# A post-norm decoder layer with a selective scan: a ring of three product buffers, and a new order of pieces

## What was changed

`dbu` becomes a ring of three buffers, indexed by the running step. On GpSimd the second half of `dt` is made in step 2 (was 3) and the second half of `u` in step 3 (was 4). In the table of pieces `atr` goes ahead of `gate1`, `wo` ahead of `qT`, `pv0` ahead of `ffn`, and `x2tr` takes bank 7 instead of 4. On ScalarE, the copy of `atr` goes ahead of the tanh of `gate1` in step 5, the first `decay` moves from step 8 to 7, and the copy of `x2tr` from step 9 to 10. On VectorE, the pieces of stage U go ahead of those of stage T, `silu` of `conv0` moves to the end of step 15, behind the C product, and the third norm's statistics move from step 14 to step 13. Some weights that serve only at the start (`fT`, `f_aux`, `bv_cols`) move into the buffer `pr`.

```diff
@@ -60,6 +60,8 @@
 
     NST = 3
 
+    NDB = 3
+
 
 
 
...
@@ -70,13 +72,13 @@
         [("outp", 7, "T"), ("pt6", 5, "U"), ("pt7", 6, "U")],
         [("conv1", 4, "A")],
         [("pv3", 6, "U"), ("gate0", 5, "S"), ("x1tr", 7, "T")],
-        [("ssp", 4, "A"), ("gate1", 6, "S"), ("atr", 7, "U")],
-        [("qT", 5, "T"), ("wo", 7, "U"), ("dt0", 4, "A")],
+        [("ssp", 4, "A"), ("atr", 7, "U"), ("gate1", 6, "S")],
+        [("wo", 7, "U"), ("qT", 5, "T"), ("dt0", 4, "A")],
         [("sc0", 5, "T"), ("dt1", 7, "A")],
         [("v", 4, "T")],
-        [("y0", 3, "S"), ("pt0", 5, "T"), ("pt1", 6, "T"), ("x2tr", 4, "U")],
+        [("y0", 3, "S"), ("pt0", 5, "T"), ("pt1", 6, "T"), ("x2tr", 7, "U")],
         [("ctr", 4, "S"), ("sc2", 5, "T")],
-        [("ffn", 7, "U"), ("pv0", 4, "T")],
+        [("pv0", 4, "T"), ("ffn", 7, "U")],
         [("pt2", 5, "T"), ("pt3", 6, "T")],
         [("xtr", 7, "B"), ("kT", 4, "S"), ("sc4", 5, "T")],
         [("pv1", 4, "T"), ("conv0-", 7, "B")],
...
@@ -191,7 +192,7 @@
         u_rep = sb("u_rep", [P, NG, R])
         b_rep = sb("b_rep", [P, NQ, R])
         c_rep = sb("c_rep", [P, 2, R])
-        dbu = sb("dbu", [P, 2, 2 * R])
+        dbu = sb("dbu", [P, NDB, 2 * R])
         st = sb("st", [P, 2 * NST, 2 * R])
 
         brow, brest = st[0:SSP, 2 * NST - 1, 0:R], st[0:SSP, 2 * NST - 1, R:2 * R]
...
@@ -754,7 +756,6 @@
                         softplus_in(0)
                     if m == 7:
                         softplus_in(1)
-                    if m == 8:
                         decay(0)
                     if m == 9:
                         logarithm(0)
...
@@ -843,7 +844,7 @@
                         copy("atr", attT[:, :])
                     if m == 7:
                         normalise(1, k - 2, r[:, 1, :, :], x2, x2_ready)
-                    if m == 9:
+                    if m == 10:
                         copy("x2tr", attT[:, :])
                     if m == 11:
                         tanh_ffn()
...
@@ -864,10 +865,12 @@
                         exp_da(m)
                     if "V" in kk and m == 0:
                         third_norm(k - 3)
-                    if "S" in kk:
+                    if "S" in kk and m != 5:
                         pieces_s(m)
                     if "U" in kk:
                         pieces_u(m)
+                    if "S" in kk and m == 5:
+                        pieces_s(m)
                     if "T" in kk:
                         pieces_t(m)
                     if "A" in kk:
...
@@ -1018,7 +1021,7 @@
                         if c == 0:
                             dve.wait_ge(dbu_ready, k * STEPS + n + 1)
                         V.tensor_tensor_scan(st[:, states(k, n), c * R:(c + 1) * R], da[:, c, :],
-                                             dbu[:, n % 2, c * R:(c + 1) * R], 0.0, ALU.mult, ALU.add).then_inc(scanned, 1)
+                                             dbu[:, (k * STEPS + n) % NDB, c * R:(c + 1) * R], 0.0, ALU.mult, ALU.add).then_inc(scanned, 1)
 
                 def times_c(n):
                     dve.wait_ge(scanned, (k * STEPS + n + 1) * 2)
...
@@ -1078,7 +1081,7 @@
                     third_norm()
 
 
-                def first_b(n):
+                def second_b(n):
                     if n == 15:
                         dve.wait_ge(th_ready[0], k + 3)
                         silu("conv0", h[:, par, 0, :], th[:, 0, :])
...
@@ -1104,6 +1107,8 @@
                     if n == 0:
                         divide(2, step, k)
                         pair_max(3, k)
+                    if n == 13:
+                        third_norm()
                     if n == 3:
                         divide(3, step, k)
 
...
@@ -1125,8 +1130,6 @@
                         subtract_max(3, k)
                     if n == 5:
                         second_norm()
-                    if n == 14:
-                        third_norm()
 
                 if k == G:
                     end_t()
...
@@ -1140,14 +1143,12 @@
                         attention_weights()
                     if "S" in kk:
                         scan(n)
+                    if "U" in kk:
+                        first_u(n)
                     if "T" in kk:
                         first_t(n)
-                    if "U" in kk:
-                        first_u(n)
                     if "A" in kk:
                         first_a(n)
-                    if "B" in kk:
-                        first_b(n)
                     if "S" in kk:
                         first_s(n)
                     if "S" in kk and not by_pool(n):
...
@@ -1156,6 +1157,8 @@
                         second_t(n)
                     if "U" in kk:
                         second_u(n)
+                    if "B" in kk:
+                        second_b(n)
                     if "S" in kk:
                         second_s(n)
 
...
@@ -1201,8 +1204,8 @@
                         pool.wait_ge(u_loaded[half], (group + 1) * N4 * 16)
                     if half == 0 and n % 2 == 0:
                         pool.wait_ge(b_loaded[q], (group + 1) * N4 * 16)
-                    wait(pool, scanned, (group * STEPS + n - 1) * 2)
-                    Q.tensor_tensor(dbu[:, n % 2, :].rearrange("p (c r) -> p c r", c=2), u_rep[:, first:first + 2, :],
+                    wait(pool, scanned, (group * STEPS + n + 1 - NDB) * 2)
+                    Q.tensor_tensor(dbu[:, (group * STEPS + n) % NDB, :].rearrange("p (c r) -> p c r", c=2), u_rep[:, first:first + 2, :],
                                     b_rep[:, q, :].unsqueeze(1).to_broadcast([P, 2, R]), ALU.mult).then_inc(dbu_ready, 1)
 
                 def times_c(n):
...
@@ -1247,9 +1250,9 @@
                         inverse_deviation(0, k - 1)
                     if "U" in kk and n == 6:
                         inverse_deviation(1, k - 2)
+                    if "S" in kk and n == 2:
+                        step_size(1, k)
                     if "S" in kk and n == 3:
-                        step_size(1, k)
-                    if "S" in kk and n == 4:
                         step_input(1, k)
                     if "A" in kk and n == 10:
                         step_size(0, k + 1)
```

More of the change, by code:

```diff
@@ L167, in decoder_layer @@
         w_out = sb("w_out", [P, NH2, D])
-        wT = sb("wT", [P, 6, D])
-        w_ffn = sb("w_ffn", [P, 2, D])
+        wT = sb("wT", [P, 4, D])
+        w_ffn = sb("w_ffn", [P, D])
         bq = sb("bq", [P, 1])
@@ L172, in decoder_layer @@
         bv = sb("bv", [P, 1])
-        bv_cols = sb("bv_cols", [P, P])
         x_in = sb("x_in", [P, NP, D])
@@ L214, in decoder_layer @@
         wraw = pr[:, 0, :, :].rearrange("p a (i d) -> p (a i) d", d=D)
+        fT, f_aux, bv_cols = pr[:, 1, 0, 0:2 * D].rearrange("p (i d) -> p i d", d=D), pr[:, 1, 1, 0:D], pr[:, 1, 1, D:2 * D]
         prT = sb("prT", [P, 3, R])
@@ L422, in attention_weights @@
                 pe.wait_ge(bv_ready, 1)
-                mm(ps[:, 5, 2 * D:3 * D], bv_cols[:, :], wT[:, 3, :], start=True, stop=True)
-                mm(ps[:, 6, 0:D], wT[:, 5, :], wraw[:, 6, :], start=True, stop=True).then_inc(pe_const, 1)
+                mm(ps[:, 5, 2 * D:3 * D], bv_cols, wT[:, 3, :], start=True, stop=True)
+                mm(ps[:, 6, 0:D], fT[:, 1, :], wraw[:, 6, :], start=True, stop=True).then_inc(pe_const, 1)
                 pe.wait_ge(act_const, 7)
-                mm(ps[:, 7, 0:D], wT[:, 4, :], w_ffn[:, 0, :], start=True, stop=True).then_inc(pe_const, 1)
+                mm(ps[:, 7, 0:D], fT[:, 0, :], f_aux, start=True, stop=True).then_inc(pe_const, 1)
                 pe.wait_ge(act_const, ACT_CONSTS)
@@ L606, in piece @@
                         wait_read("x2tr")
-                        rows_times(bank, attT, w_ffn[:, 1, :], CH + D)
+                        rows_times(bank, attT, w_ffn[:, :], CH + D)
                 def products_of(pair, group):
@@ L662, in attention_weights @@
                 act.wait_ge(pe_const, 1)
-                A(wT[:, 0:4, :], ps[:, 4, :].rearrange("p (i d) -> p i d", i=4), ACT.Copy).then_inc(act_const, 1)
-                A(wT[:, 4:6, :], ps[:, 5, 0:2 * D].rearrange("p (i d) -> p i d", i=2), ACT.Copy).then_inc(act_const, 1)
+                A(wT[:, :, :], ps[:, 4, :].rearrange("p (i d) -> p i d", i=4), ACT.Copy).then_inc(act_const, 1)
+                A(fT, ps[:, 5, 0:2 * D].rearrange("p (i d) -> p i d", i=2), ACT.Copy).then_inc(act_const, 1)
                 act.wait_ge(pe_const, 2)
-                A(w_ffn[:, 0, :], ps[:, 6, 0:D], ACT.Copy).then_inc(act_const, 1)
+                A(f_aux, ps[:, 6, 0:D], ACT.Copy).then_inc(act_const, 1)
                 A(w_in[:, CH:2 * CH], w_in[:, CH:2 * CH], ACT.Copy, scale=0.5).then_inc(act_const, 1)
@@ L670, in attention_weights @@
                 act.wait_ge(pe_const, 3)
-                A(w_ffn[:, 1, :], ps[:, 7, 0:D], ACT.Copy).then_inc(act_const, 1)
+                A(w_ffn[:, :], ps[:, 7, 0:D], ACT.Copy).then_inc(act_const, 1)
```

(2 more changed lines are left out.)

## The computation

```python
# 1. selective scan: 256 channels, 16 states, convolution over 4 positions
raw, gate = split(x @ W_in);  h = silu(conv(raw) + conv_b)
ts, B, C = split(h @ W_x);    dt = softplus(ts @ W_dt + b_dt)
dA = exp(dt[..., None] * A);  dBu = dt[..., None] * B[:, :, None, :] * h[..., None]
state = dA * state + dBu                  # over the 64 positions
y = (state * C).sum(states) + h * D
x = norm(x + (y * silu(gate)) @ W_out)
# 2. cross attention: 16 heads of 8 channels; q from x, k and v from ctx, a key mask
x = norm(x + softmax(q @ k.T / sqrt(8), mask) @ v @ Wo + bo)
# 3. feed-forward part: three 128 x 128 weights, no activation between them
x = norm(x + tanh(x @ W @ aux1 @ aux2 + bias))
```

## The kernel as it stood

| | us |
|---|---|
| median of 3 runs (lowest, highest) | 1254.1 (1246.98, 1254.3) |
| the profiled execution's own time | 1251.65 |
| its span in the profile | 1249.7 |
| VectorE (DVE) busy | 1088.9 (87%) |
| GpSimd (POOL) busy | 999.9 (80%) |
| TensorE (PE) busy | 938.9 (75%) |
| ScalarE (ACT) busy | 785.3 (63%) |
| dbu products, line 1205, GpSimd, 256 of them | 602.6, 2.360 each |
| scans, line 1020, VectorE, 512 of them | 594.9, 1.204 each |
| exponentials, line 699, ScalarE, 512 of them | 343.5, 0.682 each |

### Profiler output for the unedited kernel

The page is one execution under the profiler, slowest core; times in us unless marked ns, Lnnn a source line. Parts: engine busy times, 40 slices in busy tenths (PEclk is TensorE's granted clock), DMA queues, the critical chain, the costliest instruction groups (busy, mean ns, idle before and its releaser), DMA issues. The chain is left out here.

```text
span 1249.7 us, 18892 instructions
## 1 busy us (share of the span) xinstructions
PE 938.9 (75%) x6380; PEld 446.7 (36%) x6380; DVE 1088.9 (87%) x1530; ACT 785.3 (63%) x1307; POOL 999.9 (80%) x636
## 2 busy tenths in 40 slices
PE   5556688787778977777887878777887777777673
PEld 2212143343333433333343334332443333334343
DVE  3577899999998998999999999999899999989962
ACT  2454565758576675857667585766767575665643
POOL 1569788897979789797979979797988979798912
PEclk9677889888989888898998988899898989878897
DMA  3546454444646434454644445465534445454000
GB/s 94 135 104 150 114 138 97 113 98 107 147 113 152 103 98 101 109 145 111 153 111 112 103 111 126 104 157 116 129 96 117 110 101 146 113 136 109 19 18 18
DMA packets 124881, 138.36 MB, mean 111 GB/s; under 512 B 34449, under 2 KB 68722, under 8 KB 124786
## 3 DMA queue, kind: packets, MB, share of 16 engines
q1 hardware_dynamic: 124786, 137.17, 46.2%
HBM read 110.89 MB, written 22.02 MB: 106 GB/s over the span
## 5 line engine op out<-in xcount | busy, mean ns | idle before, releaser
L1205 POOL TENSOR_TENSOR dbu<-u_rep,b_rep 128x1024 f32<-128x1024 f32 x256 | 602.6, 2360 | 139.1 <-DMA u_rep<-u_rows 83.9
L1020 DVE TENSOR_TENSOR_SCAN st<-ps,dbu 128x512 f32<-128x512 f32 x512 | 594.9, 1204 | 56.7 <-POOL dbu L1205 31.9
L699 ACT ACTIVATE ps<-dt_rep,a_rep 128x504 f32<-128x504 f32 x512 | 343.5, 682 | 200.8 <-DVE st L1020 195.6
L510 PE MATMUL ps<-st,ysel 128*32 128x512 f32 x1024 | 156.6, 688 | 143.9 <-DVE st L1027 86.5
L1215 POOL TENSOR_TENSOR st<-st,c_rep 128x1024 f32<-128x1024 f32 x96 | 226.5, 2360 | 0.0
L1027 DVE TENSOR_TENSOR st<-st,ps 128x1024 f32<-128x1024 f32 x160 | 194.3, 1214 | 7.4 <-PE ps L629 6.0
L532 PE MATMUL ps<-xTp,w_conv 128*128 128x512 f32 x256 | 135.4, 657 | 0.0
L713 ACT ACTIVATE pr<-pr 128x1024 f32<-128x1024 f32 x64 | 67.6, 1056 | 98.0 <-DVE pr L996 98.0
L480 PE MATMUL ps<-ident,pr 128*128 128x128 f32 x512 | 82.8, 315 | 35.0 <-ACT pr L713 34.0
L629 PE MATMUL ps<-ssp,selc 96*128 96x512 f32 x160 | 90.1, 646 | 25.0 <-DVE st L1027 25.0
L480 PEld LDWEIGHTS ps<-ident,pr 128*128 128x128 f32 x512 | 67.0, 162 | 84.2 <-issue 83.3
(11 more groups left out here) (126 smaller groups left out, 1257.4 us busy)
## 6 DMA issues: line engine op xcount, KB each, us to landing
dt_rep<-dt_rows SPq DMA_DIRECT2D x128, 256.0 KB, 4.4
u_rep<-u_rows SPq DMA_DIRECT2D x128, 256.0 KB, 7.4
b_rep<-bc_rows SPq DMA_DIRECT2D x256, 64.0 KB, 4.2
c_rep<-bc_rows SPq DMA_DIRECT2D x192, 64.0 KB, 7.3
dt_rows<-dt SPq DMA_DIRECT2D x32, 256.0 KB, 2.1
u_rows<-u SPq DMA_DIRECT2D x32, 256.0 KB, 2.0
x_in<-in_x_dram SPq DMA_DIRECT2D x16, 256.0 KB, 3.7
ctx_in<-in_ctx_dram SPq DMA_DIRECT2D x16, 256.0 KB, 3.0
```

The source lines that it names most:

```text
L510: last = mm(ps[j * C32:(j + 1) * C32, Y_BANK, :], ysel[:, :], st[:, states(group, n), c * R:(c + 1) * R], start=False, stop=q == NQ - 1, s ...
L699: A(batches(da[:, c, :])[:, :, 1:], batches(dt_rep[:, first + c, :])[:, :, 1:], ACT.Exp, scale=a_rep[:, first + c, q:q + 1]).then_inc(exp_ ...
L1020: V.tensor_tensor_scan(st[:, states(k, n), c * R:(c + 1) * R], da[:, c, :], dbu[:, n % 2, c * R:(c + 1) * R], 0.0, ALU.mult, ALU.add).then ...
L1205: Q.tensor_tensor(dbu[:, n % 2, :].rearrange("p (c r) -> p c r", c=2), u_rep[:, first:first + 2, :], b_rep[:, q, :].unsqueeze(1).to_broadc ...
```

## Measured

The kernel now needs 3.1% less time.

The changed kernel took 1213.64 us (median of 4 runs, 1211.91 to 1215.11), the kernel before 1254.2 us beside it. The ratio is 0.9691, with a 95% interval of 0.9656 to 0.9726: 3.1% faster, 39 us by the ratio (41 by the two medians).

The account below looks back on a forecast made before the run. The prediction took VectorE to set the pace, with only its waits to be won back. Gains of 16, 2 and 6 us less 4 lost made 20 us, from 1254 to 1234 us, range 1210 to 1255.

Parts of the forecast that it names:

- VectorE sets the pace, and only its waits can be won: Steady part: VectorE busy 132.52 of 140 us, GpSimd 122.49; only VectorE's own waits, some 7.5 us there, can be won.
- The third buffer's effect on GpSimd: GpSimd makes products one scan sooner: most of its 55.3 us waiting goes; C products start at scan end, not 2.4 us later.
- Half of the 31.9 us in which scans waited for a product, 16 us: Scans' waits for dbu products: the third buffer wins half; part is the start, where the ring can't help.
- A quarter of the 23.3 us in which scans waited for exponentials, 6 us: Scans' waits for exponentials: earlier products releasing states and ScalarE's new order together win 6 us.
- Sum: 16 + 2 + 6 - 4: Whole kernel: dbu waits 16, earlier dt and u 2, exponentials 6, less 4 for gates, making 20 us gained.
- The two large terms: Scans' waits on VectorE: 16 us won from waits for dbu products and 6 us from waits for exponentials.
- only the last group's 2 us: u_rep's load starts about 2 us sooner; of GpSimd's 83.9 us waiting, only this lies on the path ending last.
- 4 us lost: Second gate behind the attention transposes on TensorE and their ScalarE copy: about 0.3 us in each of 16 groups.
- The rival outcome of 1270 us from the reordered pieces: VectorE's queue: gates, queries, feed-forward rows delayed about 1.5 us a group, eating the ring's gain; slower by over 1%: 0.11.

## Looking back

### Why the prediction was right in direction and in its range, and half the size

The forecast was 1234 us, 20 us less than before, with 1210 to 1255 us as the range; measured were 1213.64 us, 39 us less by the ratio of 0.9691 (interval 0.9656 to 0.9726).

**The main cause.** Two engines in turn set the pace within an iteration, and the change shortened both of their paths. One is VectorE's queue of scans, held up once an iteration for 1.75 us by an exponential that stood behind a blocked copy on ScalarE. The other is GpSimd's queue, which ran without a gap for 33 us of each 72 us iteration (33.10 of 33.33 us busy, VectorE 30.27), and which with two product buffers (`dbu`) began that stretch with a product that had to wait for a scan's buffer. With the third buffer alone the kernel took 0.9937 of the time, with the later copy of x2 alone 0.9986, with both 0.9803, with the whole change 0.9691. With all of the change but the third buffer, it took 1246.73 us (0.9971), and the scans' waits for products stood at 47.0 us instead of 19.4. So most of the gain hangs on the third buffer: 33 of the 41 us between the medians go with it, though alone it brings 9 (1241.92 us beside 1251.27).

**VectorE sets the pace, and only its waits can be won: right.** Its busy time stayed at 1088.8 us, and its idle time fell by 39.5 us, the whole difference of the spans. But it was half the truth, because the average hid the second engine. GpSimd was 80% busy over the span and 99% in the stretch that counted.

**The third buffer's effect on GpSimd: right.** The forecast had GpSimd's 55.3 us of waiting for scans ahead of its products go for the most part (5.6 us are left), and its `C` product start when the scan ends instead of a product later; after the change the `C` product at 638.65 us starts at the scan's end, its neighbour's `dbu` product already made.

**Half of the 31.9 us in which scans waited for a product, 16 us: about right as a row, wrong as a price.** The row fell by 12.5 us. What the third buffer is worth is not that row, however, since the row shows only by how much GpSimd was the later of two. Alone it brought 9 us; beside the later copy it brought 21 (1248.83 to 1228.3), and beside the rest of the change 33. Once the other wait is gone and the buffers are still two, the row grows to 50.6 us (kernel before, later copy alone).

**"A quarter of the 23.3 us in which scans waited for exponentials, 6 us": this is the term that was mis-sized.** Nearly all of it went; 3.5 us are left, none above 0.7. Of the 23.3 us, 22.6 were one event: about 1.75 us before the same scan in each of 13 iterations, with the same thing ahead of it on ScalarE, a copy that waited about 1.10 us for TensorE's transposes of x2. The change moves this copy by a step, with its bank and one piece of TensorE's order. With these put back, the kernel took 1235.38 us (0.9894), 22 us more. The forecast put part of its term down to earlier products, but with the third buffer alone these waits stayed (13 times, 22.7 us, between 200 and 1100 us). The timeline around one such wait shows the copy; the forecast took a share of the total instead.

**"Sum: 16 + 2 + 6 - 4": the adding failed too.** The two large terms are not independent. The later copy was worth 2 us with two product buffers, 14 with three (1241.92 to 1228.3), and 22 in the changed kernel.

**dt and u a step earlier, "only the last group's 2 us": too little.** With them put back, the median was 1220.19 us, about 7 us more, and none of it was lost in the steady part, where an iteration took 69.72 and 69.69 us. By one trace of each, the last groups gave 3.7 us and the first ones 3.3 us. The forecast had left out the first ones, where the pipeline fills; that no product is in stock there would explain it, but was not tested. GpSimd's wait for `u_rep` halved (65.8 to 32.0 us) at no gain in between.

**The new order of the pieces, "4 us lost" for the gates: not borne out.** The waits for a gate's tanh were 8.0 us before and 9.5 after, but the rise does not come from the order: with the third buffer and the later copy they were 11.9 us under the old order and 11.9 under the new. The new order as a whole, which the forecast priced by this loss alone, brought about 8 us (1228.3 to 1220.19 us, dt and u late in both): a gain that the sum lacks. The rival outcome of 1270 us from the reordered pieces did not come about, even without the third buffer (1246.73 us, 0.9971). What each of the places brings (the gates, queries behind the output projection, the third norm, the first decay) was not tried one by one.

So the range held and the size did not: the exponentials' term, the new order and the early dt and u were each put too low, and the two large terms were added although each needs the other.

The Trainium skill, on the page "Perfetto Trace Analysis", section "Optimization Strategy" under "Identifying Performance Opportunities", says that a gap which repeats for a stretch on the engine that should be full can mean too few buffers. This case agrees for one of the two repeating gaps: between 200 and 1100 us scans waited 33 times, 29.0 us, for a product in the kernel with the later copy alone, and 13 times, 8.4 us, once it had the third buffer. The other, just as regular at 1.75 us, was the place of a copy in an in-order queue. The same section of the Trainium skill says that a kernel can have regimes with different most-contended engines; here they alternate within one iteration (before the change GpSimd 33.10 and VectorE 30.27 of 33.33 us in one half, VectorE 33.08 and GpSimd 26.50 of 34 us in the other).

### What to carry to other kernels

Where two engines hand buffers to each other, before pricing a wait, ask what the engine on the other side would do next if it were gone, and look at that engine's busy share in the stretch and not over the span. Where each of two fixes gives next to nothing, try them together before dropping either; here 0.6% and 0.1% became 2.0%, and 3.1% with the rest. A total of waits that comes to one constant length per iteration is one event of the schedule: find it once in the timeline, and take that wait as wholly gone or wholly kept; what its going is worth then depends on the other engine.

### What the runs showed of the hardware

TensorE fell to its lower clock for a few microseconds at least three times in the iteration from 600 to 672 us of the changed kernel, and the copy that ScalarE waited for fell into such a stretch. Here are windows around that place, and one window in each of the two other stretches (columns as in the earlier trace rows: start:end, us; busy PE, PEld, DVE, ACT, POOL; the third value from the end is the granted clock):

```profile
604.00:605.00 1.00, 1.00 (x4) 0.48 (x4) 1.00 (x2) 0.31 (x1) 1.00 (x1) 0.50 0.18 26
...
634.00:640.00 6.00, 4.37 (x20) 2.67 (x21) 6.00 (x7) 4.69 (x8) 3.86 (x3) 0.50 0.00 0
640.00:646.00 6.00, 6.00 (x58) 3.46 (x57) 5.82 (x6) 5.45 (x10) 6.00 (x4) 0.95 0.00 0
...
652.00:653.00 1.00, 1.00 (x8) 0.00 (x0) 1.00 (x2) 0.68 (x1) 1.00 (x2) 0.50 0.37 143
```

and TensorE's rows at the start of the one around the copy:

```profile
635.25 1.94 PE L512 MATMUL ps<-st,ysel 128*32 128x512 f32 x8 [4.04 <-DVE st L1030]
...
637.57 1.94 PE L482 MATMUL ps<-ident,pr 128*128 128x128 f32 x8 [0.38 <-ACT pr L715]
```

The granted clock is 0.50 there, that is 1.2 GHz, behind 4.04 us in which TensorE did nothing, and 0.95 in the window after. Eight transposes took 1.94 us; at 1173.61 us in the same run, where the granted clock was 1.00, eight took 1.06 us:

```profile
1173.61 1.06 PE ps L482 x8
```

The slow stretch is in both kernels; before the change it comes behind 3.99 us without a matmul, and eight transposes of probabilities in it took 1.94 us as well:

```profile
658.31 1.94 PE L510 MATMUL ps<-st,ysel 128*32 128x512 f32 x8 [3.99 <-DVE st L1027]
660.63 1.94 PE L480 MATMUL ps<-ident,pr 128*128 128x128 f32 x8 [0.38 <-ACT pr L713]
```

Before, ScalarE's copy stood behind it. After, the copy starts at 642.54 us, 2.2 us after TensorE's transposes of x2 ended. An estimate from these rows: at 1.06 us the eight transposes would have been done 0.88 us sooner, which is most of the 1.10 us that the copy waited. So the low clock may be part of that wait; no run kept the clock up at this place, and its share stays open.
